# Inverse norms of queries and keys: one power on GpSimd in place of a shift and Newton steps on VectorE

**Profile.** The page is one execution under the profiler, slowest core; times in us unless marked ns, Lnnn a source line. Parts: engine busy times, 40 slices in busy tenths (PEclk is TensorE's granted clock), DMA queues, the critical chain, the costliest instruction groups (busy, mean ns, idle before and its releaser), DMA issues. The chain is left out here.

```text
span 845.7 us, 15481 instructions
## 1 busy us (share of the span) xinstructions
PE 728.6 (86%) x4832; PEld 596.8 (71%) x4832; DVE 674.9 (80%) x1591; ACT 521.9 (62%) x1407; POOL 454.8 (54%) x420
## 2 busy tenths in 40 slices
PE   2678789798887979889798746999999999999997
PEld 2566677677676768667677634888887888788886
DVE  6786788998988999889895544987888788877875
ACT  2554677577775768666576422667666756775663
POOL 5576566576665766756763433454434434443441
PEclk9989899899998999989899977999999999999999
DMA  5010000000000010010000001000000000000000
GB/s 159 26 51 27 19 20 21 20 20 2 20 20 19 20 33 2 20 34 20 20 15 7 19 0 57 1 1 1 1 14 1 1 1 14 1 1 1 14 1 13
DMA packets 13983, 15.59 MB, mean 18 GB/s; under 512 B 1616, under 2 KB 12368, under 8 KB 13904
## 3 DMA queue, kind: packets, MB, share of 16 engines
q1 hardware_dynamic: 13904, 14.61, 6.1%
HBM read 7.26 MB, written 1.05 MB: 10 GB/s over the span
## 5 line engine op out<-in xcount | busy, mean ns | idle before, releaser
L433 POOL TENSOR_TENSOR l_weights<-l_weights,l_inv 128x512 f32<-128x512 f32 (+3 forms) x144 | 145.8, 1014 | 173.6 <-DVE l_inv L692 173.6
L699 DVE TENSOR_TENSOR l_WL<-l_wT_ps,l_WH 128x512 fp32r<-128x512 f32 (+3 forms) x144 | 95.3, 662 | 52.8 <-ACT l_WH L510 52.4
L510 ACT CAST l_WH<-l_wT_ps 128x512 fp32r<-128x512 f32 (+3 forms) x144 | 82.1, 570 | 74.6 <-PE l_wT_ps L829 74.2
L160 POOL TENSOR_TENSOR rot<-rot_a,rot_b 128x512 f32<-128x512 f32 x64 | 81.5, 1284 | 58.7 <-PE win_bank L1388 50.4
L520 ACT ACTIVATE l_weights<-l_scores,l_negmax 128x512 f32<-128x512 f32 (+3 forms) x144 | 97.7, 679 | 20.2 <-DVE l_negmax L685 19.9
L685 DVE TENSOR_REDUCE l_negmax<-l_scores 128x1 f32<-128x512 f32 (+3 forms) x144 | 95.2, 662 | 3.8 <-PE l_scores L90 1.6
L1199 ACT ACTIVATE win_weights<-win_scores,win_negmax 128x128 f32<-128x128 f32 x256 | 90.9, 374 | 6.3 <-DVE win_negmax L1339 6.0
L1110 POOL TENSOR_TENSOR win_weights<-win_weights,win_inv 128x512 f32<-128x512 f32 x64 | 66.7, 1042 | 44.5 <-DVE win_inv L1353 44.5
L829 PE MATMUL l_wT_ps<-ident,l_weights 128*128 128x128 f32 x552 | 85.4, 276 | 0.6 <-POOL l_weights L433 0.6
L829 PEld LDWEIGHTS l_wT_ps<-ident,l_weights 128*128 128x128 f32 x552 | 69.7, 143 | 18.5 <-POOL l_weights L433 1.5
L168 POOL TENSOR_TENSOR rot<-rot,norm_inv 128x512 f32<-128x512 f32 x64 | 64.9, 1044 | 15.5 <-DVE norm_inv L155 15.5
(11 more groups left out here) (200 smaller groups left out, 2022.4 us busy)
## 6 DMA issues: line engine op xcount, KB each, us to landing
win_V<-win_V SPq DMA_DIRECT2D x32, 192.0 KB, 3.1
l_raw<-l_w_all_in SPq DMA_DIRECT2D x6, 519.0 KB, 3.7
x_tok<-l_x_in SPq DMA_DIRECT2D x4, 256.0 KB, 3.7
out_dram<-l_out_tok SPq DMA_DIRECT2D x4, 256.0 KB, 2.3
tables<-l_w_all_in SPq DMA_DIRECT2D x2, 288.0 KB, 3.9
l_int_w<-l_w_int_in SPq DMA_DIRECT2D x1, 576.0 KB, 5.9
l_tab<-l_rotary_in SPq DMA_DIRECT2D x1, 512.0 KB, 5.0
l_raw<-l_w_all_in SPq DMA_DIRECT2D x1, 512.0 KB, 4.5
```

Source lines behind the costliest of these rows:

```text
L160: return nc.gpsimd.tensor_tensor(keep["rot"][:, i, :], keep["rot_a"][:, i % 2, :], keep["rot_b"][:, i % 2, :], ALU.add)
L433: nc.gpsimd.tensor_tensor(w, w, inv[:, T % 8:T % 8 + 1].to_broadcast([P, n]), ALU.mult)\
L510: nc.scalar.copy(WH[:, j % 2, 0:n, i * P:(i + 1) * P], wT_ps[:, T % 2, 0:n * P].rearrange("p (k q) -> p k q", q=P))\
L699: nc.vector.tensor_tensor(WL[:, j % 2, 0:n, i * P:(i + 1) * P], wT_ps[:, T % 2, 0:n * P].rearrange("p (k q) -> p k q", q=P), f32(WH[:, j % ...
```

**Timings so far.**

| what | value |
|---|---|
| time, median of 3 runs | 844.18 us (841.9 to 844.24) |
| the profiled execution's span | 845.7 us |
| causal block | about 0 to 80 us |
| windowed block | about 80 to 490 us |
| last block | the rest |
| 100 to 280 us, busy: PE, DVE, ACT, POOL | 152.87, 157.59, 123.85, 117.71 of 180.00 us |

**Task.**

```
def l2norm(t):
    return t / jnp.clip(jnp.linalg.norm(t, axis=-1, keepdims=True), 1e-12)
...
q = l2norm(q) * qs
k = l2norm(k) * ksc
q, k = rotary_xpos(q, k)
o = local_attention(q, k, v)
```

**Patch.** Of the 12 VectorE instructions of `norm_part` for a unit, 11 go: the shift, the subtraction from the constant, and three Newton steps of three instructions, each waiting for the one before. VectorE keeps the floor, now in place, and GpSimd raises the 128x32 tile to the power -0.5 in one instruction, with a constant tile of -0.5 as second operand. VectorE's wait on `norm_applied` goes. The NORM item, formerly in three parts at -2.573, -2.391 and -2.293, has one position, -3.07; VectorE's own shift of -0.134 stays. By these numbers the floor comes ahead of the row maximum (S) that preceded it, and on GpSimd the power comes ahead of the product I of one window tile (position -2.432 with its shift) and of the feed-forward items A (-2.99 to -2.45), which precede the four NA.

```diff
...
                                    keep["sq"][:, i % 2, :].rearrange("p (h d) -> p h d", d=DH), AX_X, ALU.add)
 
 
-def norm_part(nc, link, keep, u, part):
-    v, y, t = keep["sumsq"][:, u % 2, :], keep["norm_inv"][:, u % 2, :], keep["newton"][:]
-    if part == 0:
-        link(nc.vector.tensor_scalar(v, v, NORM_FLOOR, None, ALU.max))
-        link(nc.vector.tensor_scalar(y.bitcast(I32), v.bitcast(I32), 1, None, ALU.logical_shift_right))
-        link(nc.vector.tensor_scalar(y.bitcast(I32), y.bitcast(I32), -1.0, RSQRT_MAGIC, ALU.mult, ALU.add))
-    link(nc.vector.scalar_tensor_tensor(t, y, -0.5, y, ALU.mult, ALU.mult))
-    link(nc.vector.tensor_tensor(t, t, v, ALU.mult))
-    return nc.vector.scalar_tensor_tensor(y, t, 1.5, y, ALU.add, ALU.mult)
+def norm_on_pool(nc, keep, u):
+    v, y = keep["sumsq"][:, u % 2, :], keep["norm_inv"][:, u % 2, :]
+    return nc.gpsimd.tensor_tensor(y, v, keep["minus_half32"][:], ALU.pow)
 
 
 def add_rotation(nc, keep, i):
...
         line += [(AT[kind], (kind,)) for kind in ("QKW", "CONSTS", "TABLES")]
 
         line += [(AT["QK", i], ("QK", i)) for i in range(NI)] + [(AT["NA", i], ("NA", i)) for i in range(NI)]
-        line += [(AT["NORM", i], ("NORM", i)) for i in range(3)]
+        line.append((AT["NORM"], ("NORM",)))
     items = [item for _, item in sorted(line)]
     by_act = {"LN", "K", "V", "Q", "GATE", "QK"}
     by_dve = {"K", "V", "Q", "X1", "OT", "YT", "UP", "GATE", "QK"}
...
                 nc.gpsimd.memset(minus_half[:], -0.5).then_inc(minus_half_ready, 1)
 
                 if causal:
+                    nc.gpsimd.memset(keep["minus_half32"][:], -0.5).then_inc(minus_half_ready, 1)
                     nc.gpsimd.memset(WH[:, :, NI - 1, 2 * P:3 * P].bitcast(F32), 0.0).then_inc(zeros_ready, 1)
                     nc.gpsimd.memset(WL[:, :, NI - 1, 2 * P:3 * P].bitcast(F32), 0.0).then_inc(zeros_ready, 1)
 
...
                     if item[0] == "QK":
                         pool.wait_ge(dve_used, ring.dve[item])
                         add_rotation(nc, keep, item[1]).then_inc(rot_added, 1)
+                    if item[0] == "NORM":
+                        pool.wait_ge(sumsq_floored, 1)
+                        pool.wait_ge(minus_half_ready, 2)
+                        norm_on_pool(nc, keep, 0).then_inc(norm_ready, 1)
                     if item[0] == "NA":
                         pool.wait_ge(norm_ready, 1)
                         pool.wait_ge(rot_added, NI)
...
                         rotate_on_dve(nc, bank[:, ring.bank(item), :], keep, 0, i).then_inc(dve_used, 1)
                         sum_squares(nc, keep, 0, i).then_inc(sumsq_done, 1)
                     elif kind == "NORM":
-                        part = item[1]
-                        if part == 0:
-                            dve.wait_ge(sumsq_done, NI)
-                        last = norm_part(nc, link, keep, 0, part)
-                        if part < 2:
-                            link(last)
-                        else:
-                            last.then_inc(norm_ready, 1)
+                        dve.wait_ge(sumsq_done, NI)
+                        v = keep["sumsq"][:, 0, :]
+                        nc.vector.tensor_scalar(v, v, NORM_FLOOR, None, ALU.max).then_inc(sumsq_floored, 1)
                     elif kind == "QKW":
                         dve.wait_ge(qk_loaded, 64)
                         nc.vector.tensor_copy(wqk_h[:], qk_raw[:]).then_inc(qkw_split, 1)
...
     ("W", 0): -1.12, "K": -1.079, "Q": -0.517, "TABLES": 0.229, "S": 0.5, "E": 1.797, "I": 1.912,
     "TR": 4.372, "V": 5.098, ("W", 1): 5.231, ("W", 2): 7.883, ("QK", 0): 8.54, ("QK", 1): 8.848,
     ("W", 3): 9.112, ("AV", 0): 9.292, ("QK", 2): 9.455, ("AV", 1): 10.066, ("QK", 3): 10.408,
-    ("AV", 2): 11.206, ("AV", 3): 12.111, ("W", 4): 12.256, "O": 12.308, ("NORM", 0): 12.495,
-    ("NORM", 1): 13.385, ("NORM", 2): 14.646, ("NA", 0): 15.616, "OT": 16.622, ("NA", 1): 17.627,
+    ("AV", 2): 11.206, ("AV", 3): 12.111, ("W", 4): 12.256, "O": 12.308, "NORM": 12.495,
+    ("NA", 0): 15.616, "OT": 16.622, ("NA", 1): 17.627,
     ("W", 5): 19.195, ("NA", 2): 22.203, ("NA", 3): 24.927,
 }
 L1_AT = {
...
 
 WIN_AT = {
     ("QK", 0): -5.018, ("QK", 1): -4.886, ("QK", 2): -4.298, ("QK", 3): -3.78, ("NA", 0): -3.054,
-    ("NA", 1): -3.051, ("NA", 2): -3.006, ("NA", 3): -2.761, ("NORM", 0): -2.573, ("NORM", 1): -2.391,
-    ("NORM", 2): -2.293, ("QT", 0): -0.732, ("QT", 1): -0.681, ("QT", 2): -0.473, ("QT", 3): -0.453,
+    ("NA", 1): -3.051, ("NA", 2): -3.006, ("NA", 3): -2.761, "NORM": -3.07,
+    ("QT", 0): -0.732, ("QT", 1): -0.681, ("QT", 2): -0.473, ("QT", 3): -0.453,
     "S": 0.5, "E": 0.532, "I": 1.278, ("VP", 0): 1.635, ("VP", 1): 2.252, "TR": 2.703, "WO": 3.2,
     "AV": 3.737, "LS": 4.149, "LT": 4.538, "LN": 5.681, "LB": 6.904, ("G", 0): 8.266, ("A", 0): 8.431,
     ("G", 1): 8.549, ("A", 1): 8.75, ("G", 2): 8.855, ("A", 2): 8.968, "W2": 10.527, "HS": 10.929,
...
         g = TU * u
         if u:
             line += [(g + WIN_AT["QK", i], ("QK", u, i)) for i in range(NI)]
-            line += [(g + WIN_AT["NORM", i], ("NORM", u, i)) for i in range(3)]
+            line.append((g + WIN_AT["NORM"], ("NORM", u)))
             line += [(g + WIN_AT["NA", i], ("NA", u, i)) for i in range(NI)]
         line += [(g + WIN_AT["QT", i], ("QT", u, i // 2, i % 2)) for i in range(NI)]
         line += [(g + WIN_AT["VP", i], ("VP", u, i)) for i in range(2)]
...
 
                         pool.wait_ge(bank_filled, ring.filled(("QT", u - 1, 1, 1)))
                         add_rotation(nc, keep, i).then_inc(rot_added, 1)
+                    elif kind == "NORM":
+                        u = item[1]
+                        pool.wait_ge(sumsq_floored, u)
+                        norm_on_pool(nc, keep, u).then_inc(norm_ready, 1)
                     elif kind == "NA":
                         _, u, i = item
                         pool.wait_ge(norm_ready, u)
...
                             dve.wait_ge(norm_ready, u - 2)
                         sum_squares(nc, keep, u, i).then_inc(sumsq_done, 1)
                     elif kind == "NORM":
-                        _, u, part = item
-                        if part == 0:
-                            dve.wait_ge(sumsq_done, NI * u)
-                            if u >= 3:
-                                dve.wait_ge(norm_applied, NI * (u - 2))
-                        last = norm_part(nc, link, keep, u, part)
-                        if part < 2:
-                            link(last)
-                        else:
-                            last.then_inc(norm_ready, 1)
+                        u = item[1]
+                        dve.wait_ge(sumsq_done, NI * u)
+                        v = keep["sumsq"][:, u % 2, :]
+                        nc.vector.tensor_scalar(v, v, NORM_FLOOR, None, ALU.max).then_inc(sumsq_floored, 1)
                     elif kind == "AV":
                         g = item[1]
                         u, t = g // TU, g % TU
...
                 "sq": sb("sq", [P, 2, 512]),
                 "sumsq": sb("sumsq", [P, 2, 32]),
                 "norm_inv": sb("norm_inv", [P, 2, 32]),
-                "newton": sb("newton", [P, 32]),
+                "minus_half32": sb("minus_half32", [P, 32]),
                 "cols": sb("cols", [P, DEPTH, COLS]),
             }
             attention_block(nc, "l0", keep, io["l0"], True)
```

More of the change, by code:

```diff
@@ L287, in attention_block @@
         norm_ready = sem("norm_ready")
+        sumsq_floored = sem("sumsq_floored")
         norm_applied = sem("norm_applied")
```

**Forecast.** It took the bound to be whether time moves from VectorE, the busiest engine, onto a stretch of GpSimd that others wait behind. 3.5 us net in 15 units (52 us) plus 2 us causal: 844 + 54 = 898 us, range 828 to 930.

**After the run.** Slower: a run takes 6.8% more time than it did.

| what | before | after |
|---|---|---|
| time, median (runs) | 844.21 us (4 runs, 841.9 to 846.22) | 901.59 us (4 runs, 900.04 to 902.43) |
| ratio, 95% interval | | 1.0678 [1.0656, 1.07] |
| span of the profiled execution | 845.7 us | 899.4 us |

What follows compares the result with a forecast made beforehand.

Steps and rivals of the forecast that it cites:

- The cost of the power: GpSimd's one power of 128x32: 0.26 us plus 32 elements at 0.19 us each, 6.3 us, if cost follows the elements.
- Where it lands: GpSimd's queue, ahead of one window tile's product, moved from 156.32 to 161.7; every other unit, also ahead of feed-forward subtractions.
- the four NA come later: GpSimd, windowed block: the four NA move from 158.39 to about 162.7, 4.3 us later.
- The hold-up: Windowed block, behind the power on GpSimd: NA 4.3 us later; after VectorE's part, 3.5 us net for each of 15 units.
- 2 us net in the causal block: Causal block: 2 us added to the windowed block's 52 us.
- VectorE's relief: VectorE, windowed block: about 3 us of queue freed in each of 15 units, taking back part of the delay.
- The rival: GpSimd's power mostly fixed cost, under 2 us; VectorE's relief worth about 1 us a unit; about 829 us; faster: chance 0.29.
- Its sign: Whole kernel, rival case: faster, about 829 us against 844.
- little slack to catch up: GpSimd, busy some 15 us of a unit's 23: 6.3 us more leaves it little slack.

**Why the prediction was right, and where its terms were not.**

The main cause of the 57.4 us (844.21 to 901.59 us, ratio 1.0678) is the length of one GpSimd instruction: the power of 128x32 takes 5.44 us, and it stands where the next work of TensorE waits behind it. (The 32 columns are four token tiles, each with the queries and keys of four heads.) With the power replaced by a product of the same tiles, 0.25 us long, and nothing else altered, the kernel took 819.77 us instead of 901.59; the full power thus costs 81.8 us, for 83 us of added GpSimd time. Against it stands what VectorE gains.

The steps by the runs, each from one kernel to the next: the norm moved to its new place with the Newton steps still on VectorE, 848.65 us (+5.0 on the 843.6 that the kernel before took beside it); the 11 VectorE instructions replaced by one short product on GpSimd, 819.77 us (-28.9); the product made a power, 901.59 us (+81.8). These sizes hold for this order of steps: no kernel had both the power and the Newton steps on VectorE, and in the changed kernel VectorE has gone slack (busy 252.32 of 394.47 us), so the split between hold-up and relief could be another along another path.

- The cost of the power was forecast from the four-element one at 6.3 us, linear in the elements. Measured: 1.02 us at 4 elements a partition, 2.91 at 16, 5.44 at 32, so 0.158 us an element on about 0.4 us. Over these three sizes it is linear; the fixed part was put at 0.26 us and the element at 0.19, 16% too long in sum.
- Where it lands: the forecast said that the product with the window weights and the feed-forward subtractions would be held up, and TensorE's transposes with them. That is what the waits show: TensorE's for the product rose from 7.3 to 42.2 us, for the subtractions from 6.0 to 40.3 us. That the four NA come later did not matter: TensorE waited 0.4 us for them.
- The hold-up was forecast at 4.3 us a unit, 65 us in 15 units, and 2 us net in the causal block. It came to 82 us, 5.1 us for each of 16 powers, though the power was shorter than forecast. The 4.3 us were the delay of NA in one unit, for which TensorE waited 0.4 us in the changed kernel; the product, which the forecast itself named as what TensorE waits for, moved by 5.4 us in the forecast's own count (156.32 to 161.7). In the trace after, a product whose input was ready at 169.28 us started at 174.90. In the units with the feed-forward part VectorE stood 6.88 us and TensorE 5.60 us, and behind such waits the granted clock was 0.50 (1.2 GHz), with matmuls 0.43 us apart instead of 0.23.
- VectorE's relief was forecast at about 3 us of its queue a unit, of which 0.8 us a unit, about 12 us in all, would come back. It was worth 28.9 us. VectorE had been the busiest engine there (307.29 of 345.75 us), and its busy time fell by 34.3 us (664.5 to 630.2), 2.1 us a unit, between the two kernels that show the relief: most of it came back, where the forecast gave a quarter. Why so much was not tried; that the maximum, the reciprocal and the copies come earlier in a shorter queue is argued.
- By these steps 15 us of hold-up too little (67 with the causal block, against 82) stood against 17 us of relief too little, and the 5.0 us of the new order were not in the sum at all. The errors nearly cancelled, and that is luck: the predicted 898 us is closer to the measured 901.59 than its terms were.
- The rival, that most of the power's time is a fixed cost, that the power takes under 2 us and the kernel about 829 us, fell with 5.44 us. Its sign was sound for its condition: with an instruction of 0.25 us in that place the kernel took 819.77 us.
- The forecast had GpSimd running its items back to back, with little slack to catch up. The trace before shows it waiting in the windowed block: 50.4 us for TensorE, 44.5 us for the inverse sums of the weights, 15.5 us for the norm, and even in the unit that was read 0.93 and 1.03 us. What counts is where those waits lie. Placed directly ahead of NA, the power cost less (876.85 us) and moved the waits: the product's and the subtractions' fell to 6.9 and 5.9 us, and the transposes of the rotated tiles waited 57.9 us for NA. Placed as extra work where GpSimd waits for TensorE anyway, 81.6 us of powers cost 34.1 us, close to the 34.5 us by which they exceed the 47.1 us of that wait, and the kernel took 853.88 us with nearly the changed kernel's work on GpSimd. So it is the place, and not the sum of GpSimd's work.

What stays open: the costs of the hold-up itself and of the lower clock behind it were not separated. TensorE's busy time, 741.3 us for the same matmuls, is 27.1 us longer than with the product (714.2 us); how much of that lies on the chain that sets the time is not shown. The relief has the same open end: TensorE's busy time fell by 14.9 us in that step (729.1 to 714.2). Nor does the relief of 28.9 us tell the instructions from the dropped chain of waits between them.

**What to carry to other kernels.**

Moving work off the busiest engine paid here only with a short instruction on the receiver (819.77 us with one of 0.25 us, 901.59 us with one of 5.44 us, against about 844 us): price the very operation at its size (here 0.158 us an element for the power, 0.0015 for a product), not the count of instructions saved. Then look at what stands behind it in the receiver's queue, since what exceeds the slack there comes back on the engine that waits: here 83 us of GpSimd time in that place cost 81.8 us. A long instruction of an in-order engine belongs in one of that engine's own long waits, where 81.6 us cost 34.1 us. That too is more than the 23.9 us that relief and new order together gained (843.62 to 819.77 us), and none of the four kernels with a power of 16 or 32 columns beat the kernel before. Here half the length gave back more than half of the cost: with the power over half of the columns, 48.2 of the 81.8 us came back.

**What the runs showed of the hardware.**

- A power on GpSimd costs 0.158 us an element of a partition (1.02 us at 4, 2.91 at 16, 5.44 at 32), a hundred times the 0.0015 us of a product (0.454 us at 128, 1.046 at 512), and the length at 32 did not vary by more than 15 ns in 16 (5427 to 5442 ns).
- A product on GpSimd slows some VectorE instructions beside it; the power did not slow the one of them that ran beside it. The normalization of 128x128 on VectorE took 1077 ns in the median where NA ran beside it, and 342 ns after the change where the power did; with the product in the power's place it was at 1078 again (minimum, median, maximum ns; before, then after):

```profile
L1265 DVE TENSOR_SCALAR win_h_tok<-win_h_tok,win_mv,win_rstd x32: 336/1077/1080, 159.2 to 493.7; 128x128 f32<-128x128 f32 x32
```

```profile
L1256 DVE TENSOR_SCALAR win_h_tok<-win_h_tok,win_mv,win_rstd x32: 336/342/347, 170.7 to 548.6; 128x128 f32<-128x128 f32 x32
```

Four of them in a row beside NA (158.39 to 162.43 us, before), and four beside the power (169.51 to 174.94 us, after):

```profile
159.16 3.36 DVE L1265 TENSOR_SCALAR win_h_tok<-win_h_tok,win_mv,win_rstd 128x128 f32<-128x128 f32 x4
```

```profile
170.75 1.11 DVE L1256 TENSOR_SCALAR win_h_tok<-win_h_tok,win_mv,win_rstd 128x128 f32<-128x128 f32 x4
```

A Newton product of two SBUF tiles, before, shows the slowing too: in the median 193 ns, it took 1.05 us beside the GpSimd product of 185.08 to 186.12 us:

```profile
185.11 1.05 DVE L154 TENSOR_TENSOR newton<-newton,sumsq 128x32 f32<-128x32 f32 x1
```

```profile
185.08 1.04 POOL L1110 TENSOR_TENSOR win_weights<-win_weights,win_inv 128x512 f32<-128x512 f32 x1 [1.44 <-DVE win_inv L1353]
```

The Trainium skill, "GPSIMD Engine Reference", section "8. Key points", says that GpSimd shares its SBUF interfaces with VectorE and that there is contention with VectorE instructions in a 2-port mode or with two SBUF inputs. The trace agrees for the products, 1.05 us against 0.19 with two SBUF inputs. Beside the power it shows none for the normalization, 0.34 us against 1.08 beside a product; what the power does to a VectorE instruction with two SBUF inputs is not shown.
